# Spiking residual attention: x at the spike's step gathered from DRAM by index, x plus spike scattered into the output as scratch and read back

## The edit

VectorE no longer picks the rate at the spike with a dense pass. From the counts of two units it forms the place of x at the spike's step in DRAM (`find_place`); GpSimd gathers 128 single floats for each unit by an indirect DMA (`fetch`), with places beyond the chunk left out, and VectorE makes the rate from them (`rate_there`). The marks and dense additions are dropped for all chunks but the last one of batch 1. For these seven chunks x is first stored whole into the output tensor (`keep_x`), GpSimd scatters x plus spike into it (`put`), and SyncE loads the chunk back to xn (`load_x1`); TensorE turns it and ScalarE copies it to xT (`turn_x1`, `turn_evict`), in place of the copy of x to xT and the turn back. The first add of a half's sub-steps moves into the next half, the loads and ScalarE's work are in another order, and the final additions of batch 1 are split 11 to 5 between VectorE (now from PSUM) and GpSimd, before 8 to 8.

```diff
--- before.py
+++ after.py
...
+        def scattered(k):
+
+            return k < B * NC - 1
+
+        def kept(k):
+
+            return 32 if k else 16
+
+        def chunk_start(u):
+            return u // G * CHUNK * D
...
+                def keep_x(b, c):
+                    k = b * NC + c
+                    if k == 0:
+                        for g in range(G):
+                            sp.wait_ge(s_xfirst[g], 16)
+                    else:
+                        sp.wait_ge(s_xin[k], 16)
+                    sp.dma_start(out_t[b, :, c * TPC:(c + 1) * TPC, :],
+                                 xn[:, k * TPC:(k + 1) * TPC, :]).then_inc(s_xin[k], 16)
+
+                def load_x1(b, c):
+                    k = b * NC + c
+                    sp.wait_ge(s_put, 16 * G * (k + 1))
+                    sp.dma_start(xn[:, k * TPC:(k + 1) * TPC, :],
+                                 out_t[b, :, c * TPC:(c + 1) * TPC, :]).then_inc(s_xin[k], 16)
+
+                def load_x_again(c):
+                    sp.wait_ge(s_msum, c + 1)
+                    load_x(1, c)
...
                 sp.dma_start(wstage, w_rows(wt)).then_inc(s_wt, 16)
-                load_mask(0)
                 sp.dma_start(wq_sb, w_rows(wq)).then_inc(s_wq, 16)
                 load_x(0, 1)
+                keep_x(0, 0)
+                load_mask(0)
+                load_x(0, 2)
+                keep_x(0, 1)
                 load_mask(1)
+                load_x(0, 3)
+                keep_x(0, 2)
                 load_mask(2)
-                load_x(0, 2)
+                keep_x(0, 3)
                 load_mask(3)
-                load_x(0, 3)
+                sp.wait_ge(s_bk, USE_WT + G)
+                sp.dma_start(wstage, w_rows(wv)).then_inc(s_wv, 16)
                 sp.dma_start(wk_sb[:, :, :], w_rows(wk)).then_inc(s_wk, 16)
                 for c in range(NC):
                     sp.dma_start(mask0[slab(c), :], mask[0:1, c * CHUNK:(c + 1) * CHUNK]
                                  .to_broadcast([SLAB, CHUNK])).then_inc(s_mrow, 16)
-
-                sp.wait_ge(s_bk, USE_WT + G)
-                sp.dma_start(wstage, w_rows(wv)).then_inc(s_wv, 16)
+                load_x1(0, 0)
+                load_x_again(0)
                 sp.wait_ge(s_bk, USE_WV + G)
                 sp.dma_start(wstage, w_rows(wo)).then_inc(s_wo, 16)
-
-                for c in range(NC):
-                    sp.wait_ge(s_msum, c + 1)
-                    load_x(1, c)
+                load_x1(0, 1)
+                load_x_again(1)
+                keep_x(1, 0)
+                load_x1(0, 2)
+                load_x_again(2)
+                keep_x(1, 1)
+                load_x1(0, 3)
+                load_x_again(3)
+                keep_x(1, 2)
+                for c in range(NC - 1):
+                    load_x1(1, c)
...
+                def fetch(u):
+
+                    pool.wait_ge(s_place, u // PAIR + 1)
+                    if u == 0:
+                        pool.wait_ge(s_zero, 1)
+                    nc.gpsimd.indirect_dma_start(
+                        xstar[:, u:u + 1], None, x_flat, bass.IndirectOffsetOnAxis(ap=place[:, u:u + 1], axis=0),
+                        element_offset=chunk_start(u), bounds_check=CHUNK * D - 1, oob_is_err=False).then_inc(s_got, 16)
+
+                def put(u):
+
+                    pool.wait_ge(s_value, u // PAIR + 1)
+                    if u % G == 0:
+                        pool.wait_ge(s_xin[u // G], kept(u // G))
+                        if u:
+                            pool.wait_ge(s_put, 16 * u)
+                    nc.gpsimd.indirect_dma_start(
+                        out_flat, bass.IndirectOffsetOnAxis(ap=place[:, u:u + 1], axis=0), xstar[:, u:u + 1], None,
+                        element_offset=chunk_start(u), bounds_check=CHUNK * D - 1, oob_is_err=False).then_inc(s_put, 16)
...
                 fill(0)
-                pool.wait_ge(s_steps, 1)
-                for b in range(B):
-                    for c in range(NC):
-                        for g in range(G):
-                            unit_start(b, c, g)
-                            if c == NC - 1 and g:
-                                unit_end(b, g - 1)
-                        if c == NC - 1:
-                            unit_end(b, G - 1)
-                        if (b, c) == (1, 2):
-                            fill(1)
+                pool.wait_ge(s_steps, 2)
+                for h in range(UNITS // PAIR):
+                    u = PAIR * h
+                    b, c = u // G // NC, u // G % NC
+                    unit_start(b, c, u % G)
+                    unit_start(b, c, u % G + 1)
+                    if c == NC - 1:
+                        unit_end(b, u % G)
+                        unit_end(b, u % G + 1)
+                    fetch(u)
+                    fetch(u + 1)
+                    if h:
+                        if scattered((u - PAIR) // G):
+                            put(u - 2)
+                            put(u - 1)
+                    if h == 13:
+                        fill(1)
...
-                        nc.scalar.copy(xT[:, k % SLOTS, g, :], pin[u % 2][:, :]).then_inc(s_xT, 1)
+                        if not scattered(k):
...
+                            nc.scalar.copy(xT[:, k % SLOTS, g, :], pin[u % 2][:, :]).then_inc(s_xT, 1)
...
+                def turn_evict(k):
...
+                    for g in range(G):
+                        bank_evict(use_back(k) + g, xT[:, k % SLOTS, g, :])
+                    A_evict(k // NC, k % NC)
+
...
                 weight_evict(wqT, USE_WQ)
-                convert_masks(0)
                 carry(0)
                 pair_evict(4)
-                weight_evict(wvT, USE_WV)
                 carry(1)
                 pair_evict(5)
-                A_evict(0, 0)
-                back_evict(0, 0)
+                convert_masks(0)
                 carry(2)
                 pair_evict(6)
-                weight_evict(woT, USE_WO)
-                convert_masks(1)
+                turn_evict(0)
                 carry(3)
                 pair_evict(7)
-                A_evict(0, 1)
-                back_evict(0, 1)
+                weight_evict(wvT, USE_WV)
                 carry(4)
                 pair_evict(8)
-                convert_masks(2)
+                turn_evict(1)
+                convert_masks(1)
                 carry(5)
                 pair_evict(9)
-                A_evict(0, 2)
-                back_evict(0, 2)
+                weight_evict(woT, USE_WO)
+                convert_masks(2)
                 pair_evict(10)
+                turn_evict(2)
                 convert_masks(3)
                 pair_evict(11)
-                A_evict(0, 3)
-                back_evict(0, 3)
+                carry(8)
+                turn_evict(3)
                 mid_y_rows(0)
                 mid_y_cols(0)
                 mid_y_heads(0)
-                carry(8)
+                carry(9)
+                pair_evict(12)
                 square_masks()
                 mid_w(0)
-                carry(9)
-                pair_evict(12)
                 carry(10)
+                pair_evict(13)
+                turn_evict(4)
+                carry(11)
                 mid_exp(0)
-                pair_evict(13)
-                A_evict(1, 0)
-                back_evict(1, 0)
-                carry(11)
                 pair_evict(14)
+                carry(12)
                 mid_part(0)
-                carry(12)
                 pair_evict(15)
+                turn_evict(5)
+                carry(13)
                 mid_z_rows(0)
-                A_evict(1, 1)
-                back_evict(1, 1)
-                carry(13)
...
-                def rate_at(u):
+                def rates_after(u):
 
                     dve.wait_ge(s_cnt, u + 1)
                     nc.vector.scalar_tensor_tensor(rate_of(u)[:, 1::2], left[:, 0:CHUNK], steps_of(u),
-                                                   rate_of(u)[:, 0::2], ALU.is_equal, ALU.mult,
-                                                   accum_out=rstar[:, u // G, u % G:u % G + 1]).then_inc(s_rs, 1)
-
-                def rates_after(u):
-
-                    dve.wait_ge(s_rs, u + 1)
-                    nc.vector.scalar_tensor_tensor(rate_of(u)[:, 1::2], left[:, 0:CHUNK], steps_of(u),
                                                    rate_of(u)[:, 0::2], ALU.is_lt, ALU.mult).then_inc(s_late, 1)
+
+                def find_place(h):
+
+                    dve.wait_ge(s_cnt, PAIR * (h + 1))
+                    units = slice(PAIR * h, PAIR * h + PAIR)
+                    nc.vector.scalar_tensor_tensor(place[:, units], cnt[:, units], -float(D), colbase[:, columns(h)],
+                                                   ALU.mult, ALU.add).then_inc(s_place, 1)
+
+                def rate_there(h):
+
+                    dve.wait_ge(s_got, 16 * PAIR * (h + 1))
```

(191 more changed lines are left out.)

79 lines of the change are left out of this document (35 added, 44 removed).

## The computation

```python
rates = relu(x) * 0.001
def step(voltage, rate_t):
    for _ in range(4):
        voltage = voltage + rate_t
        spikes = floor(voltage)
        voltage = voltage - spikes
    return voltage, spikes                  # only the last sub-step's spike goes out
x1 = x + all_spikes / 0.001                 # the first layer

tp = cond @ Wt.T                            # per head: a = <tp, q>, qmod = sum a q, the same for all rows
q, k, v = x1 @ Wq.T, x1 @ Wk.T, x1 @ Wv.T   # in heads of 32
attn = softmax(where(mask, qmod @ k.T / sqrt(32), min_float))
out = x1 + (attn @ v) @ Wo.T                # all rows of the mask are the same: one output row for each batch
```

## Baseline

| | before |
|---|---|
| time, median of 3 (lowest to highest) | 272.75 us (272.17 to 275.3) |
| profiled execution: its time, its span | 273.02 us, 271.3 us |
| VectorE (DVE) busy | 224.1 us, 83% |
| TensorE (PE) busy | 157.0 us, 58% |
| ScalarE (ACT) busy | 150.6 us, 56% |
| GpSimd (POOL) busy | 60.4 us, 22% |
| HBM read, written | 17.96 MB, 8.39 MB |

### Its profile

One profiled execution on the slowest core, in us unless ns is written; L12 is line 12 of the kernel. 1 busy time (PEld: TensorE's weight loads), 2 busy tenths in 40 slices (PEclk: granted clock), 3 DMA queues, 4 the chain that ended last, 5 costly groups with the idle time before them and its releaser, 6 DMA issues.

```text
span 271.3 us, 3608 instructions
## 1 busy us (share of the span) xinstructions
PE 157.0 (58%) x1163; PEld 100.7 (37%) x1163; DVE 224.1 (83%) x537; ACT 150.6 (56%) x217; POOL 60.4 (22%) x87
## 2 busy tenths in 40 slices
PE   3697994682860467267483018573758669997000
PEld 2485864451530244055121007222536246554000
DVE  1999489999999999999999999999999805302960
ACT  4729979789959695744717277827663241112000
POOL 6000000010001363010101000101313099801980
PEclk9995659556596557757759557977557997999755
DMA  5999954300310040050000000000000016440681
GB/s 162 335 404 411 384 183 161 149 2 0 103 53 0 5 152 2 0 157 0 0 0 1 0 0 4 0 1 2 0 0 0 4 66 246 155 157 0 257 314 54
DMA packets 13655, 26.62 MB, mean 98 GB/s; under 512 B 632, under 2 KB 2880, under 8 KB 13120
## 3 DMA queue, kind: packets, MB, share of 16 engines
q1 hardware_dynamic: 13632, 26.35, 26.8%
HBM read 17.96 MB, written 8.39 MB: 97 GB/s over the span
## 4 chain that ended last, share of the span: by engine, by line
DVE 33%; issue 29%; POOL 12%; ACT 11%; PE 7%; DMA 3%; SPq 1%; POOLq 1%; DVEq 1%; ACTq 0%
POOL xn L465 12%; DVE arena L729 11%; DVE arena L769 5%; DVE arena L762 4%; DVE xT L841 3%; ACT arena L537 3%; ACT xn L615 3%; PE pbk L212 3%; DMA xT<-in_L_cond_Wt_dram 3%; ACT arena L521 2%; DVE arena L735 2%; DVE arena L746 2%; ACT xT L528 2%; PE pM L1171 1%; DVE vpre L798 1%
## 5 line engine op out<-in xcount | busy, mean ns | idle before, releaser
L537 ACT ACTIVATE arena<-arena 128x2056 uint8<-128x2056 f32 x24 | 46.0, 1917 | 27.1 <-DVE arena L831 25.9
L729 DVE TENSOR_TENSOR_SCAN arena<-arena,vend 128x1024 f32<-128x1024 f32 x24 | 56.0, 2348 | 4.2 <-ACT arena L537 4.1
L212 PE MATMUL pbk<-ident,xT 128*128 128x128 f32 x192 | 38.2, 355 | 8.7 <-ACT woT L507 3.0
L479 POOL COPY arena<-vend 128x1 f32<-128x1 f32 x24 | 8.7, 361 | 147.8 <-ACT arena L537 147.8
L521 ACT ACTIVATE arena<-pin 128x1024 f32<-128x1024 f32 x32 | 33.0, 1032 | 14.4 <-PE pin L212 14.4
L465 POOL TENSOR_TENSOR xn<-xn,arena 128x512 f32<-128x512 f32 x24 | 33.2, 1421 | 23.8 <-ACT arena L607 23.8
L212 PEld LDWEIGHTS pbk<-ident,xT 128*128 128x128 f32 x192 | 29.5, 183 | 16.0 <-issue 4.6
L212 PE MATMUL pin<-ident,xn 128*128 128x128 f32 x128 | 26.6, 371 | 3.7 <-DMA xn<-in_x_dram 2.4
L212 PEld LDWEIGHTS pin<-ident,xn 128*128 128x128 f32 x128 | 20.6, 192 | 14.8 <-issue 10.5
L755 DVE SCALAR_TENSOR_TENSOR arena<-arena,cnt 128x513 f32<-128x513 f16 x32 | 24.2, 755 | 0.2
L762 DVE SCALAR_TENSOR_TENSOR arena<-arena,cnt 128x512 f32<-128x512 f16 x32 | 23.9, 747 | 0.0
(11 more groups left out here) (133 smaller groups left out, 232.3 us busy)
## 6 DMA issues: line engine op xcount, KB each, us to landing
xn<-in_x_dram SPq DMA_DIRECT2D x7, 1024.0 KB, 7.6
xn<-in_mask_SxS_bk_dram SPq DMA_DIRECT2D x4, 1024.0 KB, 15.7
out_dram<-xn SPq DMA_DIRECT2D x4, 1024.0 KB, 4.3
out_dram<-xn SPq DMA_DIRECT2D x7, 512.0 KB, 2.8
xn<-in_x_dram SPq DMA_DIRECT2D x4, 256.0 KB, 4.0
xT<-in_L_cond_Wt_dram SPq DMA_DIRECT2D x1, 1024.0 KB, 6.9
xT<-in_L_cond_Wq_dram SPq DMA_DIRECT2D x1, 1024.0 KB, 11.7
wk_sb<-in_L_cond_Wk_dram SPq DMA_DIRECT2D x1, 1024.0 KB, 20.3
```

The source lines that it names most:

```text
L212: last = nc.tensor.transpose(dst[:, i * P:(i + 1) * P], s, ident[:, :])
L537: nc.scalar.activation(spilt, rest_of(u).unsqueeze(2).to_broadcast([P, CHUNK + 2, SUB]), ACT.Copy, accum_out=vend[:, u // G, u % G:u % G + ...
L729: nc.vector.tensor_tensor_scan(path[:, u % 2, 2:PATH], rate_of(u), rate_of(u), begin, ALU.add, ALU.add).then_inc(s_path, 1)
```

## Forecast, written ahead of the run

VectorE was taken to bound the long middle: about 51 us of its work removed, 8 us added, net 43 us. 272.75 - 43 + 6 for stalls gave about 235 us, 8 in 10 within 220 to 253.

## On the chip

New time over old: 1.0256, so slower.

The kernel takes 281.62 us (279.04 to 284.33, 4 runs) where the kernel before, beside it, takes 273.79 us (272.17 to 275.3): 1.0256 times as long, with a 95% interval of 1.0145 to 1.0367. It became slower; the forecast was 235 us. Ratios leave out the runs more than 1.5% above the fastest of their kernel, such as the one of 284.33 us whose profile is shown, and so differ a little from those of the medians.

The account below looks back on a forecast made before the run.

Parts of the forecast that it names:

- VectorE bounds the long middle, and 43 us of its work go: Long middle: VectorE works 12.73 of 12.80 us; about 51 us of its work removed, 8 us added, net 43 us.
- A half (two units of 128 channels by 512 steps) falls from 12.8 to 9.9 us: Each carried half in the middle: with dense passes gone from VectorE, its time falls from 12.8 to about 9.9 us.
- The gather is just hidden in 4 to 6 us: Between finding the place and the late rate: gather takes 4 to 6 us, covered by some 6 us of VectorE work.
- Six us to give back for stalls, and nearly all of the 43 us on the path: Whole kernel: nearly all 43 us shorten the path; 6 us return as stalls, mostly where masks, weights or attention share ScalarE.
- The tail: taken as even: End of the kernel: the last gather and the new split of the final additions cancel.
- The way to the slower side, GpSimd setting the pace at over 3.2 us for each indirect transfer: Four indirect transfers a half: above 3.2 us each GpSimd sets the pace; at 4 us, about 315 us; slower overall 0.10.

## Review

### Why the prediction was wrong

**The cause.** The change took 42.4 us of work from VectorE, but put two round trips to DRAM in its place: the gather of x at the spikes, and for each chunk of 512 steps the scatter into the output tensor and the readback. VectorE's idle time grew from 47.2 to 100.9 us, 11.3 us more than the work saved, and the kernel went from 273.8 to 281.6 us. With VectorE's wait for the gathered values put off and the readback left out, it took 263.0 us: the two round trips cost 18.6 us, which is why it is slower and not faster. DMA's share of the chain that ended last rose from 3% to 20%. The rest of the missing gain is not DRAM's: without the round trips the kernel still took 28 us more than the forecast. There TensorE and ScalarE, which hand each chunk to one another in a fixed order, had the larger part of the chain (25% and 27% beside VectorE's 12%, in a version with VectorE's waits for batch 0's attention moved); that they set the pace everywhere is argued and not shown.

**VectorE bounds the long middle, and 43 us of its work go: right.** Busy time fell from 224.1 to 181.7 us. In the kernel before, cutting 13 us of mask casts from ScalarE won only 4.3 us, none of it in the stretches of the middle.

**A half (two units of 128 channels by 512 steps) falls from 12.8 to 9.9 us: too short by 0.7 us.** A half without waits took 10.6 us (scans at 47.75 and 58.37 us). The rate, the first addition and two more small operations now stand in a row between the two scans, which start 2.95 us apart where it was 2.32 us. The sum counted these operations by their duration.

**The gather is just hidden in 4 to 6 us: wrong in the halves where 1 MB transfers run.** In a quiet half the second gather was there within 2.1 us of the end of its issue, and nothing waited. Beside two 1 MB loads it took 5.2 us, and VectorE stood 2.96 us. The estimate used a load of 256 KB that took 4.0 us and left out that the readbacks and the next loads of x start just when the next gather does. Nor was the middle as quiet before the change as it was taken to be: beside 1 MB loads of x the DMA engines were 34%, 42% and 52% busy in the stretches of 6.7 to 6.8 us from 68, 95 and 115 us on. The waits came to 16.7 us; holding the late 1 MB transfers back cut those of the halves from the fifth to the last but one from 12.6 to 3.7 us. Taking the rate from a constant, with the wait for the gather put off until x plus spike is formed some 4 us later, won 11.4 us (270.3 us). The Trainium skill, "DMA: Bandwidth & Descriptors", section "SWDGE vs HWDGE vs iDMA", has GpSimd's and SyncE's transfers in different internal queues of the same DMA engines, which take turns; the trace agrees that a gather of 128 single floats is not ahead of a large transfer, though no run here shows the turns.

**Six us to give back for stalls, and nearly all of the 43 us on the path: the step that failed.** VectorE's idle time grew by 53.7 us. The term named a right place, ScalarE standing in its order at a chunk read back and turned by TensorE before a carry (its sum of the rates after the spike, which VectorE's next scan needs), and sized it as a few collisions with masks and weights. The trace shows one of these: the carry's input was ready at 93.7 us, ScalarE took the turned chunk, cast a mask, began the carry at 98.3 us, and VectorE stood 6.0 us. With the readback left out it stood 6.5 us there, and with this carry put ahead of the chunk and the cast 1.4 us, so this stall comes of ScalarE's new order and not of DRAM. The sum took each latency as covered or not by itself, and took VectorE's busy time as the path. What it should have asked is how long the same halves take on the chain of TensorE and ScalarE once VectorE has nothing to do. Three runs speak for this. Delaying the first readbacks by 5 and 8 us, with later ones held in the same way, made the kernel 15 us slower (296.7 us), and ScalarE stood 40.4 us in place of 19.0 us at the turned chunks: they have little slack. With both round trips off, moving VectorE's waits to later places did not help (265.7 us against 263.0): two stretches of the halves gained 9.9 us, and the ninth to twelfth halves and the tail lost 13.0 us. And in that kernel, cutting 13 us of mask casts on ScalarE made those four halves 8.0 us shorter (60.1 to 52.1 us) and the kernel 10.8 us by the medians (255.0 us; 5.1 us beside the lowest run with full casts), with TensorE and ScalarE at 29% and 26% of the chain that ended last and VectorE at 10%.

**The tail: taken as even, 7.8 us longer.** The last gather was waited for 1.7 us, and the final additions, 11 of them on VectorE from PSUM at 0.68 us each, made the end from the first addition on 3.6 us shorter (21.3 to 17.8 us). But the last scattered chunk now goes through DRAM ahead of it, on the chain that ended last (start us, us):

```profile
204.59 2.96 POOL out_dram L570
207.85 3.87 DMA out_dram<-xstar,place
211.73 5.12 DMA xn<-out_dram
216.90 3.83 PE pbk L237 x16
```

16 us pass from the scatter's issue to the turned chunk, all ahead of the products that start the tail. With the readback alone left out, the stretch from the last half's scans to the end took 65.1 us, as long as before the change, in place of 72.9 us; with both round trips left out it took 61.2 us. Part of this is TensorE's clock. In both kernels TensorE stood 8.2 us and came back with a few products at a granted clock of 0.50, the lower of its levels (1.2 GHz). In the changed kernel it then stood 4.9 us more for the readback, and the turn and the products up to the output row of batch 0 ran at 0.50 to their end. Without the readback the same work followed at once, at 0.89, most of it at 2.4 GHz, and took 9.8 us in place of 14.1 us. The changed kernel, then the one without the readback (window, length, busy us and count of TensorE, its weight loads, VectorE, ScalarE and GpSimd, granted clock, DMA share, GB/s):

```profile
216.90:231.00 14.10, 11.97 (x71) 5.79 (x75) 4.05 (x14) 3.46 (x8) 1.03 (x1) 0.50 0.01 2
209.30:219.10 9.80, 7.67 (x68) 4.14 (x67) 7.33 (x29) 3.46 (x7) 2.69 (x2) 0.89 0.01 2
```

So 4.3 us of what the readback costs in the tail is TensorE's slower clock, a term that the prediction did not have.

**The way to the slower side, GpSimd setting the pace at over 3.2 us for each indirect transfer: wrong in its mechanism.** The kernel did become slower, but not in this way. GpSimd took 1.21 us for a gather and 2.07 us for a scatter, 6.6 us in a half.

**What stays open.** The kernel with neither round trip, with VectorE's waits moved and with short casts, at 255 us, is still 20 us above the forecast. The longer half is an estimated 10 us of it (0.7 us in 14 halves); the rest was not taken apart. No run put ScalarE's order of before back, so what the new order costs as a whole is not known. With VectorE's waits moved and both round trips kept the times spread from 268.9 to 279.7 us, so what that order is worth by itself is not settled.

### What to carry to other kernels

Before taking work from the engine that is always busy, add up the chain of the others as if that engine took no time: here 42 us of saved work turned into 54 us of waiting. A small gather whose result is needed within a few microseconds should not share its moment with large transfers (5.2 us here in place of at most 2.1 us), above all if the same loop starts both. Data that must come back through DRAM before an engine that works in order may go on puts scatter, landing, load and turn (16 us here) in a row with everything behind it, and TensorE, which stood idle for it, did what came next at the lower of its clocks here.

### What the runs showed of the hardware

GpSimd's issue of an indirect transfer of 128 single floats took 1.0 to 1.3 us as a rule, but 2.5 to 3.2 us when it met one of VectorE's scans of 2.35 us, each of which reads two inputs in SBUF: the scatter at 58.80 us took 2.75 us under the scan of 58.37 us, the next one, while VectorE waited, 1.00 us. The first ended 0.8 us after the scan did (61.55 against 60.72 us), as if it had only then begun. The Trainium skill, "SBUF — State Buffer", section "SBUF: two separate sides", says that VectorE and GpSimd share a pair of ports under an exclusive lock, and counts VectorE's operations with two inputs in SBUF among those that hold it against a GpSimd operation that reads SBUF; the trace agrees with a whole wait rather than a shared rate.
